# Expert loop of a mixture of experts: up products with the weights standing and the rows moving

## The edit

The up products now have a 128x128 block of the weights standing and the 128 turned rows moving, so that `p1` and `p3` come out turned: 48 matmuls of 128 columns for a tile instead of 12 of 512. The hidden tile needs no turn: the 8 transposes, their two copies and `hT` go, and the down product takes `hid` and `hid_lo` as they are. `p1` and `p3` have two buffers each, and the turn of the next rows stands between the two up products.

```diff
-        p1 = pb("p1", [P, FF])
-        p3 = pb("p3", [P, FF])
+        p1 = [pb(f"p1_{i}", [P, FT, P]) for i in range(2)]
+        p3 = [pb(f"p3_{i}", [P, FT, P]) for i in range(2)]
...
-                    act.activation(hT[:, i % 2, 0, :, :], pht[0][:, 0, :, :], ACT.Copy).then_inc(ht_hi_made, 1)
...
                     steps = [(h, w, d) for d in range(DT) for h, w in ((0, we_hi), (0, we_lo), (1, we_hi))]
-                    for n, (h, w, d) in enumerate(steps):
-                        at = which * W3 + d * FF
-                        ins = pe.matmul((p1, p3)[which][:], xT[:, i % 2, h, d, :],
-                                        w[:, bass.ds(expert, 1), at:at + FF].rearrange("p a c -> p (a c)"),
-                                        start=n == 0, stop=n == len(steps) - 1)
+                    for f in range(FT):
+                        for n, (h, w, d) in enumerate(steps):
+                            at = which * W3 + d * FF + f * P
+                            ins = pe.matmul((p1, p3)[which][i % 2][:, f, :],
+                                            w[:, bass.ds(expert, 1), at:at + P].rearrange("p a c -> p (a c)"),
+                                            xT[:, i % 2, h, d, :], start=n == 0, stop=n == len(steps) - 1)
...
-                    for f in range(FT):
-                        pe.transpose(pht[0][:, 0, f, :], hi_half(hid[:, i % 2, :])[:, 2 * f * P + 1:2 * (f + 1) * P:2], ident_b[:])
-                    for f in range(FT):
-                        ins = pe.transpose(pht[1][:, 0, f, :], hid_lo[:, i % 2, f * P:(f + 1) * P], ident_b[:])
-                    ins.then_inc(ht_ready, 1)
...
-                            ins = pe.matmul(py[i % 2][:, 0:D], hT[:, i % 2, h, f, :],
+                            ins = pe.matmul(py[i % 2][:, 0:D], z,
...
                     for j in tiles_:
                         up(mine, 0, j, q)
-                        turn_hidden(j - 1, q)
-                        up(mine, 1, j, q)
                         if not last or j + 1 < tiles_.stop:
                             turn_x(j + 1, q)
+                        up(mine, 1, j, q)
                         down(before, j - 1, q)
```

More of the change, by code:

```diff
@@ L1266, in mixture @@
         hid_lo = sb("hid_lo", [P, 2, FF], BF16)
-        hT = sb("hT", [P, 2, 2, FT, P], BF16)
         y_out = sb("y_out", [P, TURN, D])
@@ L1270, in mixture @@
         y_high = sb("y_high", [P, ST, D])
-        p1 = pb("p1", [P, FF])
-        p3 = pb("p3", [P, FF])
+        p1 = [pb(f"p1_{i}", [P, FT, P]) for i in range(2)]
+        p3 = [pb(f"p3_{i}", [P, FT, P]) for i in range(2)]
         pxt = pb("pxt", [P, 2, DT, P], BF16)
-        pht = [pb(f"pht{i}", [P, 2, FT, P], BF16) for i in range(2)]
         py = [pb(f"py{i}", [P, 512]) for i in range(2)]
@@ L1288, in mixture @@
         hid_lo_made = sem("hid_lo_made")
-        ht_ready = sem("ht_ready")
-        ht_hi_made, ht_lo_made = sem("ht_hi_made"), sem("ht_lo_made")
         down_ready = sem("down_ready")
@@ L1346, in silu @@
                     need(act, hid_made, q, TURN, i)
-                    act.activation(act_s[:, i % 2, :], p1[:], ACT.Silu).then_inc(silu_made, 1)
+                    act.activation(act_s[:, i % 2, :], p1[i % 2][:].rearrange("p f c -> p (f c)"), ACT.Silu).then_inc(silu_made, 1)
                 def results(i, q=0):
-                    need(act, ht_ready, q, TURN, i + 1)
-                    need(act, down_ready, q, TURN, i + 1)
-                    act.activation(hT[:, i % 2, 0, :, :], pht[0][:, 0, :, :], ACT.Copy).then_inc(ht_hi_made, 1)
                     need(act, down_ready, q, TURN, i + 1 + 2)
@@ L1363, in _ @@
                 act.sem_inc(y_made, 2)
-                act.sem_inc(ht_hi_made, 1)
+                act.sem_inc(silu_made, 1)
                 act.wait_ge(routed, 1)
@@ L1489, in hidden @@
                 def hidden(i, q=0):
-                    need(dve, silu_made, q, TURN, i + 1)
+                    need(dve, silu_made, q, TURN, i + 1 + 1)
                     need(dve, up3_ready, q, TURN, i + 1)
-                    dve.tensor_tensor(hid[:, i % 2, :], act_s[:, i % 2, :], p3[:], ALU.mult).then_inc(hid_made, 1)
+                    need(dve, down_ready, q, TURN, i + 1)
+                    dve.tensor_tensor(hid[:, i % 2, :], act_s[:, i % 2, :], p3[i % 2][:].rearrange("p f c -> p (f c)"),
+                                      ALU.mult).then_inc(hid_made, 1)
                 def low(i, q=0):
@@ L1497, in low @@
                                       ALU.subtract).then_inc(hid_lo_made, 1)
[L1499 to L1502, removed]
                 def turn(q, tiles_, last):
                     for j in tiles_:
-                        turn_low(j - 1, q)
-                        hidden(j, q)
                         if not last or j + 1 < tiles_.stop:
                             turn_x(j + 1, q)
+                        hidden(j, q)
                         low(j, q)
                 dve.sem_inc(hid_made, 1)
-                dve.sem_inc(ht_lo_made, 1)
                 dve.tensor_copy(before_b[:], rows_before)
@@ L1520, in _ @@
                 turn_x(0)
+                turn_x(1)
                 hidden(0)
-                turn_x(1)
                 low(0)
                 body(turn, dve)
-                turn_low(MT - 1)
                 dve.wait_ge(low_gathered, 16 * ST)
@@ L1552, in up @@
                     else:
-                        need(pe, hid_made, q, TURN, i + 1)
+                        need(pe, hid_made, q, TURN, i - 1 + 1)
                     steps = [(h, w, d) for d in range(DT) for h, w in ((0, we_hi), (0, we_lo), (1, we_hi))]
-                    for n, (h, w, d) in enumerate(steps):
-                        at = which * W3 + d * FF
-                        ins = pe.matmul((p1, p3)[which][:], xT[:, i % 2, h, d, :],
-                                        w[:, bass.ds(expert, 1), at:at + FF].rearrange("p a c -> p (a c)"),
-                                        start=n == 0, stop=n == len(steps) - 1)
+                    for f in range(FT):
[4 more added lines that the diff above has]
+                                            xT[:, i % 2, h, d, :], start=n == 0, stop=n == len(steps) - 1)
@@ L1560, in up, with down @@
                     ins.then_inc((up1_ready, up3_ready)[which], 1)
-                def turn_hidden(i, q=0):
+                def down(expert, i, q=0):
                     need(pe, hid_lo_made, q, TURN, i + 1)
-                    need(pe, ht_hi_made, q, TURN, i + 1)
-                    need(pe, ht_lo_made, q, TURN, i + 1)
-                    for f in range(FT):
-                        pe.transpose(pht[0][:, 0, f, :], hi_half(hid[:, i % 2, :])[:, 2 * f * P + 1:2 * (f + 1) * P:2], ident_b[:])
-                    for f in range(FT):
-                        ins = pe.transpose(pht[1][:, 0, f, :], hid_lo[:, i % 2, f * P:(f + 1) * P], ident_b[:])
-                    ins.then_inc(ht_ready, 1)
@@ L1572, in down @@
-                def down(expert, i, q=0):
-                    need(pe, ht_hi_made, q, TURN, i + 1 + 1)
-                    need(pe, ht_lo_made, q, TURN, i + 1 + 1)
                     need(pe, y_made, q, TURN, i + 1)
                     for f in range(FT):
-                        for n, (h, w) in enumerate(((0, we_hi), (0, we_lo), (1, we_hi))):
+                        hi = hi_half(hid[:, i % 2, :])[:, 2 * f * P + 1:2 * (f + 1) * P:2]
+                        lo = hid_lo[:, i % 2, f * P:(f + 1) * P]
@@ L1578, in down @@
+                        for n, (z, w) in enumerate(((hi, we_hi), (hi, we_lo), (lo, we_hi))):
                             at = W2 + f * D
-                            ins = pe.matmul(py[i % 2][:, 0:D], hT[:, i % 2, h, f, :],
+                            ins = pe.matmul(py[i % 2][:, 0:D], z,
                                             w[:, bass.ds(expert, 1), at:at + D].rearrange("p a c -> p (a c)"),
@@ L1612, in _ @@
                 up(first, 0, 0)
+                turn_x(1)
                 up(first, 1, 0)
-                turn_x(1)
                 body(turn, pe)
-                turn_hidden(MT - 1)
                 down(pe.value_load(owner[0:1, MT - 1:MT], min_val=0, max_val=E - 1), MT - 1)
```

## What the kernel has to compute

```python
x = x + attention(layernorm(x), ctx_1024, ...)      # 2048 rows of 256, 16 heads
y = layernorm(x)
# ffn, 8 experts, 2 per row, width 512 inside:
scores = einsum('td,ed->te', y, gate_w)
weights, idx = top_k(softmax(scores), 2)
weights = weights / sum(weights)
x1 = silu(einsum('td,efd->tef', y, w1))
x3 = einsum('td,efd->tef', y, w3)
out_all = einsum('tef,edf->ted', x1 * x3, w2)
x = x + einsum('tkd,tk->td', take_along_axis(out_all, idx), weights)
```

## Where the time went without the edit

| what | value |
|---|---|
| time, median of 3 executions | 1375.66 us (1371.43 to 1379.09) |
| the profiled execution's own time | 1374.27 us |
| its span | 1372.4 us |
| mean granted clock of TensorE, 160 us stretch 1160 to 1320 | 0.99 to 1.00 |
| TensorE busy, 1200 to 1240 | 38.88 of 40 us |
| VectorE, ScalarE busy, 1200 to 1240 | 17.30, 12.14 of 40 us |
| up products: matmuls, mean of one | 468, 386 and 385 ns |
| down products: matmuls, mean of one | 468, 273 ns |
| register operations of the sequencer (PEldq), up products' line | 156 fused of 46 ns, 156 ALU of 32 ns |
| the same, down product's line | 156 fused of 46 ns, 156 ALU of 32 ns |
| idle of TensorE ahead of the up products, put down to issue | 5.0 us in 5 pieces |

### One profiled run, no edit

How to read it: one execution, slowest core, us unless ns; L and a number is a source line. 1 busy time by engine, 2 the same in 40 slices (tenths; PEclk the granted TensorE clock), 3 DMA queues, 4 the chain that set the end, 5 groups by cost and what they waited for, 6 DMA issues and landing times. The chain is left out here.

```text
span 1372.4 us, 31832 instructions
## 1 busy us (share of the span) xinstructions
PE 1109.0 (81%) x10406; PEld 719.9 (52%) x10407; DVE 1052.8 (77%) x1791; ACT 650.2 (47%) x1196; POOL 695.0 (51%) x496
## 2 busy tenths in 40 slices
PE   1648888989879888998988888899958843999992
PEld 0324555556546555555655555566647741666661
DVE  5647998999799799889979989999937761444444
ACT  3524555555555555555555555556636630332330
POOL 0063754765575486467458546745536747000046
PEclk9868999999999999999999999999978965999997
DMA  7043122321412422151141214212038704211134
GB/s 247 16 101 105 35 56 62 105 51 37 131 36 55 120 48 48 35 139 44 40 132 44 56 45 122 51 37 60 13 116 310 265 9 134 66 54 54 55 95 142
DMA packets 99015, 115.58 MB, mean 84 GB/s; under 512 B 45197, under 2 KB 79054, under 8 KB 98638
## 3 DMA queue, kind: packets, MB, share of 16 engines
q1 hardware_dynamic: 88270, 86.92, 23.4%
q10 hardware_dynamic: 7552, 18.51, 4.2%
q0 software_dynamic: 3072, 8.39, 1.9%
HBM read 43.61 MB, written 30.80 MB: 54 GB/s over the span
## 5 line engine op out<-in xcount | busy, mean ns | idle before, releaser
L800 DVE TENSOR_REDUCE part_max<-mx 128x1 f32<-128x427 f32 x768 | 419.3, 592 | 71.3 <-PE mx L583 70.4
L708 ACT ACTIVATE prob<-sc 128x512 f32<-128x512 f32 x640 | 348.6, 595 | 226.3 <-PE sc L571 223.1
L887 POOL TENSOR_TENSOR prob_lo<-prob 128x1024 bf16<-128x1024 f32 x128 | 251.3, 1963 | 265.7 <-ACT prob L708 265.7
L583 PE MATMUL mx<-K,Q 128*128 128x427 bf16 x768 | 241.8, 356 | 87.0 <-DVE part_max L800 56.8
L609 PE MATMUL pv<-VV,prob 128*128 128x129 bf16 x2560 | 274.3, 224 | 1.8 <-POOL prob_lo L887 1.6
L611 PE MATMUL pv<-VV,prob_lo 128*128 128x65 bf16 x2560 | 265.5, 195 | 0.0
L812 DVE TENSOR_TENSOR prob_lo<-prob 128x1024 bf16<-128x1024 f32 x192 | 253.9, 1322 | 6.4 <-ACT prob L708 6.3
L609 PEld LDWEIGHTS pv<-VV,prob 128*128 128x128 bf16 x2560 | 236.7, 99 | 33.7 <-issue 3.0
L571 PE MATMUL sc<-Q,K 65*128 65x512 bf16 x640 | 249.1, 389 | 0.0
L570 PE MATMUL sc<-Q,K 128*128 128x512 bf16 x640 | 248.5, 388 | 0.5 <-ACT prob L708 0.5
L611 PEld LDWEIGHTS pv<-VV,prob_lo 128*128 128x128 bf16 x2560 | 231.9, 100 | 27.0 <-issue 2.5
(11 more groups left out here) (186 smaller groups left out, 1866.3 us busy)
## 6 DMA issues: line engine op xcount, KB each, us to landing
we<-in_w_exp ACTq DMA_DIRECT2D x16, 768.0 KB, 5.7
q32s<-q SPq DMA_DIRECT2D x128, 64.0 KB, 2.0
Q<-next_q_hi SPq DMA_DIRECT2D x32, 256.0 KB, 3.6
attention_out<-o_out SPq DMA_DIRECT2D x64, 128.0 KB, 2.0
o_in<-attention_out SPq DMA_DIRECT2D x16, 512.0 KB, 5.8
expert_inputs<-zeros SPq DMA_DIRECT2D x7, 768.0 KB, 5.3
expert_outputs<-zeros SPq DMA_DIRECT2D x7, 768.0 KB, 6.8
VV<-next_v SPq DMA_DIRECT2D x16, 322.5 KB, 3.7
```

What stands on the lines that cost most here:

```text
L583: ins = pe.matmul(mx[:, bank, 0:pl.width], Q1[a][:, c * QC + qt * P:c * QC + (qt + 1) * P], K1[a][:, k0:k0 + pl.width], start=True, stop=True)
L708: act.activation(prob[:, s % PRING, j, :], sc[n % 2][:], ACT.Exp, scale=HD ** -0.5).then_inc(exp_done, 1)
L800: dve.tensor_reduce(part_max[:, b_ % 2, qt, h:h + 1], mx[:, pl.part_banks(qt, h)[0]:pl.part_banks(qt, h)[-1] + 1, 0:pl.width], mybir.AxisL ...
L887: pool.tensor_tensor(prob_lo[:, s % PRING, 0:g, :], prob[:, s % PRING, 0:g, :], hi_half(prob[:, s % PRING, 0:g, :])[:, :, 1::2], ALU.subtr ...
```

## On the chip

Slower: a run takes 3.7% more time than it did.

The changed kernel takes 1426.85 us (median, 1424.09 to 1429.55) against 1375.86 us (1371.43 to 1379.15) for the one before: a ratio of 1.0369, interval 1.0349 to 1.0390, so 51 us slower. The forecast said slower, but only 1388 us, and its range ended at 1402.

What follows compares the result with a forecast made beforehand. The prediction took TensorE's sequencer, making register-dependent weight addresses, as the bound after the change. It summed 1375.7 + 12 (tiles) + 2.5 (loop jumps) - 1.5 (end) = 1389 us, and predicted 1388 us, range 1362 to 1402.

Steps and rivals of the forecast that it cites:

- what the change does for the array: Expert loop, TensorE: up products about 2.7 us against 2.6, hidden transposes' 0.45 us gone, about 4.2 us a tile.
- the sequencer as the bound: Expert loop: feeding the array with register-dependent weight addresses takes TensorE's sequencer 4.9 us a tile, 0.3 more than before.
- the price of a group: Up and down products: about 0.235 us per address group of three matmuls; 20 groups a tile, 4.7 us.
- 0.2 us for the transposes and the owner's number: 4.9 us a tile: Expert loop: 0.2 us of sequencer time added to the 4.7 us of 20 groups, giving 4.9 us a tile.
- the number of tiles: Expert loop: 0.3 us more a tile counted over 39 tiles, about 12 us.
- each jump back of the loop: Expert loop: five jumps back, some 0.5 us more each because the sequencer has less lead, 2.5 us.
- The 1.5 us that the forecast gave back at the end: End of the kernel: one hidden turn and its copy go, saving about 1.5 us.

## Afterwards

### Why the prediction was wrong

**The main cause.** The changed kernel is 51 us slower because TensorE's sequencer, which makes the addresses of the expert's weights from a register, has become the bound of the expert loop. The change splits 12 up matmuls a tile into 48, and 8 distinct addresses into 32. A tile now takes 6.17 us instead of 4.66; with the jumps of the loop that is 46.3 us over the 30 steps from tile 0 to tile 30, whose store releases the first of the gathers at the end. With all weights read at one address through the same register, and every matmul, load and wait left in place, a tile takes 4.21 us and the kernel 1358.31 us.

**Right, the figure in part by luck: what the change does for the array.** The forecast put a tile at about 4.2 us by the array alone, from 128-column transposes that started some 56 ns apart. With constant addresses it measured 4.21 us, against 4.57 us for the kernel before under the same edit: 0.45 us of transposes gone, 0.1 us more for 48 small matmuls than for 12 large ones. The forecast had both terms. But taken from its 4.64 us they make 4.3 and not 4.2: the figure came out by luck, because the 4.64 us held some 0.1 us of register work that constant addresses take away. The array's gain is worth 8.5 us of the whole (1359.95 against 1368.42), and it is all lost.

The Trainium skill, page "TensorE: Matmul & The Clock Gate", section "Back-to-back issue gap", gives about 81 ns a matmul as the sustained spacing for pairs of load and matmul with 128 columns. The changed kernel seems to agree, with 0.245 us for three, 82 ns each. But with constant addresses the same pairs run at 56 ns for 24 matmuls in a row, so here the measurement decides against reading the 82 ns as the array's.

**Right: the sequencer as the bound, and the price of a group.** The forecast read 0.235 us from four groups of the down product (one fused and one ALU operation, three matmuls with their loads) and counted 20 such groups a tile. After the change a group measured 0.245 us and the count was exact: 624 fused operations over 39 tiles are 16 for the up products, and 156 are 4 for the down product.

**Wrong: the step "0.2 us for the transposes and the owner's number: 4.9 us a tile".** This is the term that was mis-sized: it measured 1.28 us, the tile of 6.14 us less its 20 groups of 4.86. From the last group of the down product at about 1254.9 us to the next up product's first register operation at 1255.8 it is 0.9 us, in which the sequencer reads the owner of the next tile: a fused operation, a load of 0.30 us, another fused operation of 0.15 us, an assertion, and then a wait that is already met. With a second reading put in beside it a tile took 0.64 us more and the kernel 1454.43 us, so the reading is exposed in full. The transposes and their waits took 0.23 us, and another wait ahead of the down product 0.1. The tile of the changed kernel adds up as 1.97 (first up product) + 0.23 (transposes) + 2.04 (second) + 1.90 (down product, reading of the owner and idle array) = 6.14 us, where the forecast had 4.9. Of the difference 1.1 us is this term and 0.2 us the groups, which were slightly dearer than 0.235 us. Over 30 steps the difference makes some 38 us, about the whole miss between 1388 and 1427 us. The records of the reading were in the trace before, 44 of 0.30 us each, where within a round they cost little because the sequencer was ahead; the forecast took a guess where those rows gave a duration.

**Wrong in the other direction: the number of tiles.** The forecast counted 39 tiles. The path leaves the loop at tile 30, whose store releases the first gathers, so only 30 steps count in full; of the tiles behind it the path shows 1.4 us, a wait of the later gathers for the store of tile 34. With the measured pitch difference of 1.5 us the 39 would have made 58 us; the forecast's smaller pitch hid this.

**The jumps and the end.** The forecast added 0.5 us for each jump back of the loop. A step over a jump took 7.6 us on average against a pitch of 6.17, 1.4 us more, where before it took 5.7 against 4.66, 1.1 us more: some 0.3 us for each, so this term was near but high. Two of the five steps in the changed kernel took 8.13 and 8.22 us instead of 7.43, with a lower granted clock behind a piece of idle time at the jump (0.70 on average from 1320 to 1325 us, so a part of it at 1.2 instead of 2.4 GHz). But the step behind each was shorter by nearly as much. In the chain of waits (start us, length us, what):

```profile
1317.08 1.44 PE py L1558 x12
...
1325.30 1.43 PE py L1558 x12
...
1330.63 1.44 PE py L1558 x12
```

The two steps together took 13.76 and 13.55 us, against some 13.6 us where the clock stayed up. So the lower clock cost about nothing: the array was slower, but the sequencer, which sets the pace, went on and had a lead afterwards.

The 1.5 us that the forecast gave back at the end did not come: the end hangs on GpSimd's gathers. From the down product of tile 30 to the end the profiled execution of the changed kernel took 3.7 us more than that of the kernel before. Of these, 1.4 are the wait for the store of tile 34, and 2.4 stand in a single gather of 8.01 us instead of 5.63; that last is one execution each and is not put down to the change.

### What to carry to other kernels

Before a matmul is split into smaller ones, count the distinct register-dependent addresses and add up all that the sequencer does in a round, its register loads and their assertions as well, beside what the array does. As long as the sequencer is ahead, little of this shows in the time; once its sum was the larger one, every item of it counted here, also those that stood there before. Turning the operands round to save transposes pays here only if the addresses no longer have to be made for each block.

### What the runs showed of the hardware

- A register operation costs the sequencer much more than its record. With one of the two up products at one address per half, 14 fewer in a tile gave 1.32 us, 0.094 us each, while the records show 46 ns (fused) and 32 ns (ALU).
- By the same numbers a plain load or matmul costs it very little: of a group's 0.245 us, 0.19 are the two register operations, which leaves 0.055 us for six instructions, an estimate of some 9 ns each. That up product fits: its 24 loads and 24 matmuls passed the sequencer from 1240.4 to 1240.8 us, some 8 ns each.
- Reading one number from SBUF into a register, with its arithmetic and assertion, is 0.64 us of sequencer time, of which the load's record is 0.30 us.
- The lead that the sequencer builds up in one product pays for the next: a product with full register work ran at 56 ns a matmul behind one with hardly any, and at 82 ns when both had it.
